# Input phase in three-tile steps, with Gram diagonals for the sums of squares, and a matrix build by chunks

## The chip, the cores and the metric

The kernel runs on the 8 cores of one Trainium2 chip, written directly as one instruction stream per engine with semaphores between them. Each core works on two sequences of its own, one after the other, and exchanges nothing with the others. The metric is the device time in microseconds (us) of the slowest core. TensorE is called PE here (its weight loads PEld), VectorE DVE, ScalarE ACT, GpSimd POOL and SyncE SP.

## The reference

For 16 sequences of 4096 tokens with 1024 features (4096 rows by D = 1024 columns each):

```python
x = x + 0.5 * ffn(layernorm(x))
x = x + attn(layernorm(x))
x = x + 0.5 * ffn(layernorm(x))

def ffn(x):                     # M = 64, INNER = 16
    s = x @ Win + bin_
    h = relu(s[..., None] * W1 + b1)          # (.., 64, 16)
    g = einsum('btmh,mh->btm', h, W2) + b2
    return g @ Wout + bout

def attn(x):                    # H = 16 heads of 64
    mq, mk = x @ Wq + bq, x @ Wk + bk
    q_w = softmax((mq @ Wqa + bqa) / 8, axis=tokens)
    pooled_q = sum over tokens of q_w * mq, by head
    k_w = softmax(((mk * pooled_q) @ Wka + bka) / 8, axis=tokens)
    pooled_k = sum over tokens of k_w * (mk * pooled_q), by head
    return (pooled_k * mq) @ Wt + bt + mq
```

## The kernel before

Tokens are on partitions in the array `xN_s` (32 blocks of 128 tokens) and features on partitions in `xT_s`. A tile `t` is 4 blocks, 512 tokens, so a sequence has NT = 8 tiles. NCH = 8 is the number of chunks of 128 features. `pb0` to `pb7` are the eight accumulation banks of 128 x 512 fp32. A sequence `si` has three phases.

**Phase A, the input phase**, applies the first ffn and prepares the attention's inputs. It never transposes the updated x: the projections of x onto 82 columns (`wa_s`: 64 ffn input columns, a column of ones for the mean, a column for a bias, 16 score columns) are made from the old x, and the contribution of the ffn output is added to them through small matrices (`wx_s`). Its software pipeline has a step k in which each engine does parts of different tiles:

- tile k: `turn` (PE transposes 4 blocks, 8 x 128 columns each, in sequence 0 alone; sequence 1 loads `xT_s` ready-made by DMA; it is done one tile ahead) and its copies to `xT_s` (blocks 0 and 2 on ACT, 1 and 3 on DVE, through `turned`, two banks); the projection (PE, 32 matmuls of 82 columns into pb4); the copies of its result (DVE, `xs_s` and `xwin_s`); the sum of squares of each token of x (ACT, 4 squares of 128 x 1024 with accumulation, "ss0"); the variance (`v_var0`, DVE), its Ln and Exp (ACT, L1093 and L1096), the scaled ffn input (DVE, `st_s`, L813) and its transpose `ffn_in` (PE L351, ACT L1103 into `sT_s`).
- tile k-1: `inner` (DVE L733, 16 tensor_scalar of 128 x 256, the hidden values `hbuf_s`), `ffn_sum` (PE L359, 16 matmuls of 256 columns into pb7, each waits for its hidden value) and `ffn_out` (ACT L1108 and L1110, into `gte_s`).
- tile k-2: `small_cols` (PE L422, then DVE L799 and L802); 8 matmuls of 512 columns with the ffn output (PE L433) and 8 adds to `xN_s` (DVE L826), through two banks, pb0 and pb1; the squares of the updated x (ACT, 4 of 128 x 1024, "ss1", each after two of the adds).
- tiles k-3 and k-4: second variance (DVE L761, L766), Ln and Exp, row `rib_s` (ACT), four row matmuls (PE L390) with their copy (ACT L1133), and `query_scores` (DVE L833).

Each engine does its parts in a fixed order, written out by hand, and waits at the head for its semaphore: whatever is behind it in that engine's stream waits too. The setup of the weights on DVE, a score-weight part (`score_weights`, PE, at step 1 of sequence 0; it needs `centred`, DVE L701) and `wt_columns` (step 6 of sequence 0) lie in the same streams.

**Phase B** takes the softmax over all tokens twice (from DVE L854) and pools, then builds a matrix of 1024 x 1090 for the sequence: DVE scales the 8 chunks of `r1_s` (L954, 128 x 1024, and L957, 66 more columns) and adds the identity to the diagonal blocks (L962); PE makes 24 units (c, g), each a sum over the 8 chunks (L545, 192 matmuls); ACT and DVE move them to `m_s`; PE makes 65 rows of `mg_s` from them (L554) and a bias row (L557).

**Phase C** makes the output with this matrix: products (L580, L583, L587), the third layernorm and ffn, the output DMA.

The order of phase A's step k on DVE before, as a sentence can say it: second variance of k-3; copies and variance of tile k; the two copies of the turned blocks; all 16 `inner`; small columns; `st_s`; the 8 adds of k-2; scores of k-3. On ACT: Ln and Exp of k-3, row copy, `ffn_in` of k-1, turned copies, Ln and Exp of k, four squares of tile k+1, `ffn_out`, four squares of k-2.

## Time and profile before

| what | value |
|---|---|
| median of the runs before | 997.02 us |
| lowest and highest of them | 995.63 and 1032.49 us |
| the profiled execution, its time | 997.43 us |
| its span on the slowest core (core 3) | 995.9 us |
| spans of the 8 cores | 987.2 to 995.9 us |
| mean granted TensorE clock of the cores | 0.80 to 0.812 of full |
| busy PE, DVE, ACT, POOL | 736.8, 558.4, 340.2, 29.4 us |

The profiled execution took 997.43 us, 1.5 us more than its longest span and 0.4 us above the median of the runs, so a sum made against the profile needs no correction of weight. Positions in it are us from the start of the span on core 3: sequence 0 has its phase A until 206, phase B until 327 and phase C until 536; sequence 1 has the three until 666, 788 and 996. Granted clock 1.00 means 2.4 GHz and 0.50 means 1.2 GHz; 0.7 is a mixture of the two over a stretch. No engine is busy all the time in phase A, where the change is mostly made.

### The profile page before, as it was taken

To read this page: it belongs to the slowest core of one execution; us is meant where nothing else is said; L and a number is where in the kernel's file an instruction comes from. 1 tells how busy PE (TensorE), PEld (TensorE's weight loads), DVE (VectorE), ACT (ScalarE), POOL (GpSimd) and SP (SyncE) were. 2 spreads that over 40 slices of the span, in tenths; PEclk is the share of its full clock that TensorE was granted. 3 is DMA by queue.
4 is the path that set the end of the run, shared out by engine and by line. 5 is a ranking of instruction groups with operands and counts; after the bars stand their busy time and mean duration, and the time that the engine had idled before them with its cause. 6 is when DMAs were issued, how large, how long until landed. Compare 5 with 4: busy or idle time off the path is not lost.

```text
span 995.9 us, 16564 instructions; the slowest of 8 cores (987.2 to 995.9 us)
## 1 busy us (share of the span) xinstructions
PE 736.8 (74%) x5262; PEld 366.8 (37%) x5262; DVE 558.4 (56%) x1532; ACT 340.2 (34%) x675; POOL 29.4 (3%) x41
## 2 busy tenths in 40 slices
PE   1367777545569999999975778745459999999995
PEld 1344354114234444444432433313324444444441
DVE  3557766642332366666665778753241256666666
ACT  1747874520001232222225888450001132222221
POOL 1100000000000000000000100000000000000000
PEclk9977777555569999999985665556559999999995
DMA  8999403806100506999989990002500002222224
GB/s 220 139 202 162 71 2 40 127 3 135 37 1 1 85 23 118 171 179 176 171 171 220 151 148 1 1 0 36 135 1 1 2 1 85 86 85 86 85 86 169
DMA packets 37448, 89.90 MB, mean 90 GB/s; under 512 B 3506, under 2 KB 11954, under 8 KB 36724
## 3 DMA queue, kind: packets, MB, share of 16 engines
q0 software_dynamic: 25632, 44.34, 32.1%
...
q8 instruction: 46, 0.75, 0.3%
...
## 4 chain that ended last, share of the span: by engine, by line
PE 63%; DVE 17%; issue 9%; ACT 6%; DMA 3%; DVEq 1%; ACTq 0%; POOL 0%; POOLq 0%; SPq 0%
PE pb L580 23%; PE pb L359 10%; PE pb L545 6%; DVE xN_s L826 6%; PE pb L596 3%; PE pb L587 3%; DVE hbuf_s L733 3%; PE pb L433 3%; DMA wxt_s<-woutT_l 2%; ACT junk_s L1088 2%; PE pb L465 2%; PE pb L583 2%; PE pb L523 1%; PE pb L490 1%; PE pb L408 1%
## 5 line engine op out<-in xcount | busy, mean ns | idle before, releaser
L1088 ACT ACTIVATE junk_s<-xN_s 128x1024 bf16<-128x1024 bf16 x192 | 202.9, 1057 | 255.3 <-DVE xN_s L983 219.1
L580 PE MATMUL pb<-m_s,xT_s 128*128 128x512 bf16 x1024 | 257.9, 380 | 1.2 <-DVE mg_s L973 1.2
L983 DVE SCALAR_TENSOR_TENSOR xN_s<-pb,stat_r,xN_s 128x512 bf16<-128x512 f32 x128 | 96.2, 751 | 135.1 <-PE pb L587 135.1
L359 PE MATMUL pb<-hbuf_s,w2d_s 128*128 128x256 bf16 x512 | 117.6, 311 | 35.3 <-DVE hbuf_s L733 35.0
L733 DVE TENSOR_SCALAR hbuf_s<-sT_s,inner_s,nb_s 128x256 bf16<-128x256 bf16 x512 | 136.7, 355 | 7.7 <-ACT sT_s L1103 7.5
L580 PEld LDWEIGHTS pb<-m_s,xT_s 128*128 128x128 bf16 x1024 | 95.9, 97 | 121.1 <-issue 13.4
L583 PE MATMUL pb<-m_s,xT_s 128*128 128x66 bf16 x512 | 99.0, 193 | 0.0
L826 DVE TENSOR_TENSOR xN_s<-pb,xN_s 128x512 bf16<-128x512 f32 x128 | 83.0, 688 | 12.6 <-PE pb L433 10.2
L359 PEld LDWEIGHTS pb<-hbuf_s,w2d_s 128*128 128x128 bf16 x512 | 50.0, 100 | 105.4 <-issue 98.2
L1037 DVE TENSOR_TENSOR r_s<-pb,xN_s 128x512 f32<-128x512 f32 x128 | 81.8, 683 | 6.5 <-PE pb L596 5.7
L433 PE MATMUL pb<-wx_s,gte_s 65*128 65x512 bf16 x128 | 63.0, 515 | 28.1 <-DVE xN_s L826 27.4
L545 PE MATMUL pb<-r_s 128*128 128x512 bf16 (+1 forms) x384 | 63.7, 329 | 14.0 <-DVE r_s L962 14.0
L583 PEld LDWEIGHTS pb<-m_s,xT_s 128*128 128x128 bf16 x512 | 49.3, 96 | 7.7
L587 PE MATMUL pb<-mg_s,gte_s 97*128 97x512 bf16 x128 | 48.4, 378 | 0.0
L1164 ACT ACTIVATE m_s<-pb 128x512 bf16<-128x512 f32 (+1 forms) x24 | 11.4, 474 | 105.7 <-PE pb L545 105.7
L545 PEld LDWEIGHTS pb<-r_s 128*128 128x128 bf16 x384 | 29.7, 99 | 48.0 <-issue 19.9
L371 PE MATMUL pb<-eyeb_s,xN_s 128*128 128x128 bf16 x256 | 24.0, 266 | 29.5 <-DVE eyeb_s L648 16.4
L596 PE MATMUL pb<-wx_s,go_s 64*128 64x512 bf16 x128 | 42.8, 424 | 3.7 <-ACT go_s L1110 2.6
L408 PE MATMUL pb<-wa_s,xT_s 128*128 128x82 bf16 (+1 forms) x512 | 36.6, 265 | 10.5 <-DVE st_s L813 4.7
L968 DVE CAST m_s<-pb 128x512 bf16<-128x512 f32 (+1 forms) x24 | 12.9, 537 | 52.2 <-PE pb L545 52.2
L433 PEld LDWEIGHTS pb<-wx_s,gte_s 65*128 65x128 bf16 x128 | 13.0, 103 | 71.3 <-issue 70.2
L408 PEld LDWEIGHTS pb<-wa_s,xT_s 128*128 128x128 bf16 x512 | 33.9, 141 | 14.3 <-issue 14.3
...
## 6 DMA issues: line engine op xcount, KB each, us to landing
...
```

Source lines behind the costliest of these rows:

```text
L359: e.matmul(pb[7][:, 0:256], w2d_s[:, h, :], h_s[:, (FI * f + h) % NHS, :], start=(h == 0), stop=(h == FI - 1)).then_inc(S["p_dg"], 1)
L408: mm = e.matmul(pb[4][:, b * NA:b * NA + ncol], xT_s[:, k, c, blk(b)], wa_s[:, c, 0:ncol], start=(c == 0), stop=(c == NCH - 1))
L433: e.matmul(pb[u % 2][:], gte_s[0:65, blk(4 * t + u // 2)], wx_s[0:65, half(u % 2)], start=True, stop=True).then_inc(S["p_x1"], 1)
L545: mm = e.matmul(pb[u % 4][:, 0:cs.stop - cs.start], r2_s[:, j, blk(c)], r1_s[:, j, cs], start=(j == 0), stop=(j == NCH - 1))
L580: e.matmul(out[:], xT_s[:, k, c, blk(b)], m_s[:, c, half(v)], start=(c == 0), stop=False)
L583: e.matmul(ext, xT_s[:, k, c, blk(b)], m_s[:, c, D:ME], start=(c == 0), stop=False)
L587: e.matmul(out[:], gte_s[:, blk(4 * k + b)], mg_s[:, half(v)], start=False, stop=True).then_inc(S["p_mm"], 1)
L733: e.tensor_scalar(out=h_s[:, n % NHS, :], in0=sT_s[:, f % 2, :], scalar1=inner_s[:, 0, h:h + 1], scalar2=nb1_s[:, h:h + 1], op0=ALU.mult, ...
L826: e.tensor_tensor(out=xN_s[:, b, half(u % 2)], in0=pb[u % 2][:], in1=xN_s[:, b, half(u % 2)], op=ALU.add).then_inc(S["v_x1"], 1)
L983: e.scalar_tensor_tensor(out=xN_s[:, nb, half(v)], in0=pb[pair + v][:], scalar=stats["r1"][:, nb:nb + 1], in1=xN_s[:, nb, half(v)], op0=AL ...
L1037: e.tensor_tensor(out=ob_s[:, slot, half(v)], in0=pb[pair + v][:], in1=xN_s[:, nb, half(v)], op=ALU.add).then_inc(S["v_x3"], 1)
L1088: e.activation(out=junk_s[:], in_=xN_s[:, nb, :], func=AF.Square, bias=0.0, scale=1.0, accum_out=stats[key][:, nb:nb + 1]).then_inc(S["s_s ...
```

## The change

Three things are changed.

1. **Phase A's step.** The order on PE, DVE and ACT is new (below). `add_ffn` uses a ring of 3 banks in sequence 0 and of 4 in sequence 1 (was 2). The hidden values are made in two halves, the adds in two halves of 4, the squares in two pairs, the turned blocks one by one through one bank, all copied by ACT (for tile 0 ACT and DVE share them as before). `ffn_sum` goes to the second half of pb6, so `ffn_in` has to wait for `ffn_out` of the tile before. The 4 first squares of a tile on ACT are gone: beside each of the 32 projection matmuls stands a second one of 128 columns, `xT_s` against itself (L406, into pb7); its diagonal is read by DVE with a mask multiply and accumulation, 4 instructions of 128 x 128 a tile (L807).
2. **Matrix build by chunks.** DVE now finishes chunk j (scaling, identity, the 66 columns) before chunk j+1, and PE does, chunk by chunk, the first 4 units and three bias-row matmuls; the other 20 units follow as before. The rows go to pb4 to pb6, `mg_s` to pb5 to pb7, and the wait for `mg_s` has moved into the first tile of phase C.
3. **Setup.** On DVE the bf16 identity and the centred input weights (`v_win`) come before the large memsets of `gte_s` and `mg_s`, which now stand behind the wait for the identity's DMA; the memset of row 64 and `wxt_s` are later; ACT makes its 8 row sums after the first two turned copies instead of at its start.

The ring, the new wait and the parts of PE's stream:

```diff
+    def ring(si):
+        return 3 if si == 0 else 4
...
-        def ffn_in(f):
+        def ffn_in(f, apart):
             e.wait_ge(S["v_st"], f + 1)
             e.wait_ge(S["s_sT"], f)
+            if not apart:
+                e.wait_ge(S["s_g"], 2 * f)
...
+        def projection(si, k):
...
+            e.wait_ge(S["v_pj"], 2 * q)
+            e.wait_ge(S["v_gr"], 4 * q)
...
+                    e.matmul(pb[4][:, b * NA:b * NA + ncol], xT_s[:, k, c, blk(b)],
+                             wa_s[:, c, 0:ncol], start=(c == 0), stop=(c == NCH - 1))
+                    mm = e.matmul(pb[7][:, blk(b)], xT_s[:, k, c, blk(b)], xT_s[:, k, c, blk(b)],
+                                  start=(c == 0), stop=(c == NCH - 1))
...
+        def add_ffn(si, t):
+            for u in range(8):
...
+                if 8 * t + u >= ring(si):
+                    e.wait_ge(S["v_x1"], n + 1 - ring(si))
...
             for k in range(NT + 4):
+                if 0 <= k - 2 < NT:
+                    add_ffn(si, k - 2)
                 if 0 <= k - 4:
+                    row_of(si, k - 4)
                 if 0 <= k - 1 < NT:
+                    ffn_sum(fidx(si, 0, k - 1), 0, 8, False)
+                if turning:
+                    turn(k + 1, 0)
+                if k < NT:
+                    projection(si, k)
+                if turning:
+                    turn(k + 1, 1)
+                    turn(k + 1, 2)
+                if 0 <= k - 1 < NT:
+                    ffn_sum(fidx(si, 0, k - 1), 8, FI, False)
                 if 0 <= k - 2 < NT:
+                    small_cols(si, k - 2)
+                if turning:
+                    turn(k + 1, 3)
+                if k < NT:
+                    ffn_in(fidx(si, 0, k), False)
```

The same for DVE:

```diff
+        def projected(si, t):
...
+                e.scalar_tensor_tensor(out=gj_s[:, b, :], in0=pb[7][:, blk(b)], scalar=1.0,
+                                       in1=eyef_s[:], op0=ALU.mult, op1=ALU.mult,
+                                       accum_out=stats["ss0"][:, nb:nb + 1]).then_inc(
+                    S["v_gr"], 1)
...
             for k in range(NT + 3):
+                if 0 <= k - 2 < NT:
+                    add_ffn(si, k - 2, 0, 4)
+                if 0 <= k - 1 < NT:
+                    inner(fidx(si, 0, k - 1), 0, 8)
                 if 0 <= k - 3:
+                    second_var(si, k - 3)
+                if 0 <= k - 2 < NT:
+                    add_ffn(si, k - 2, 4, 8)
+                if k < NT:
+                    projected(si, k)
+                if 0 <= k - 1 < NT:
+                    inner(fidx(si, 0, k - 1), 8, FI)
+                if k < NT:
+                    ffn_scaled(si, k)
+                if 0 <= k - 2 < NT:
+                    small_cols(si, k - 2)
+                if 0 <= k - 3:
+                    query_scores(si, k - 3)
```

And for ACT, where `ffn_in` of k-1 and the row copy come first and Ln, Exp and the row of k-3 lie at the dots:

```diff
+                if turning:
+                    turned_out(k + 1, 0)
...
+                if 0 <= k - 2 < NT:
+                    second_squares(si, k - 2, 0, 2)
+                if turning:
+                    turned_out(k + 1, 1)
+                if 0 <= k - 2 < NT:
+                    second_squares(si, k - 2, 2, 4)
+                if turning:
+                    turned_out(k + 1, 2)
+                if k < NT:
+                    ln_exp("t0", "r0", k, "v_var0", "s_ln0", "s_r0", si * NT + k)
+                if 0 <= k - 1 < NT:
+                    ffn_out(fidx(si, 0, t), gte_s[0:64, t * TT:(t + 1) * TT], False)
+                if turning:
+                    turned_out(k + 1, 3)
```

The first place is PE in a step of sequence 0's phase A (k = 5). `xN_s` by `eyeb_s` is a transpose of `turn`, `hbuf_s` by `w2d_s` is `ffn_sum`, `gte_s` by `wx_s` with 512 columns feeds an add. Before:

```order
L390 MATMUL pb<-eyeb_s,rib_s 1x128 [waits sem_s_ri,sem_s_rr,sem_v_xw]
L390 MATMUL pb<-eyeb_s,rib_s 1x128 x3
L408 MATMUL pb<-wa_s,xT_s 128x82 [waits sem_s_xt,sem_v_xt,sem_v_pj,sem_v_st]
L408 MATMUL pb<-wa_s,xT_s 128x82 x31
L351 MATMUL pb<-eyeb_s,st_s 128x128 [waits sem_v_st,sem_s_sT]
...
L422 MATMUL pb<-wx_s,gte_s 128x82 [waits sem_s_g,sem_s_rr]
L422 MATMUL pb<-wx_s,gte_s 128x82 x3
L359 MATMUL pb<-hbuf_s,w2d_s 128x256 [waits sem_s_g,sem_v_h]
L359 MATMUL pb<-hbuf_s,w2d_s 128x256 [waits sem_v_h] x15
L433 MATMUL pb<-wx_s,gte_s 128x512 [waits sem_v_x1] x8
```

and of the change, up to the head of the projection:

```order
L417 MATMUL pb<-wx_s,gte_s 128x512 [waits sem_s_g,sem_v_x1]
L417 MATMUL pb<-wx_s,gte_s 128x512 [waits sem_v_x1] x7
L435 MATMUL pb<-eyeb_s,rib_s 1x128 [waits sem_s_ri,sem_s_rr,sem_v_xw]
L435 MATMUL pb<-eyeb_s,rib_s 1x128 x3
L371 MATMUL pb<-hbuf_s,w2d_s 128x256 [waits sem_s_g,sem_v_h]
L371 MATMUL pb<-hbuf_s,w2d_s 128x256 [waits sem_v_h] x7
L385 MATMUL pb<-eyeb_s,xN_s 128x128 [waits sem_ld_xN6,sem_s_xt]
L385 MATMUL pb<-eyeb_s,xN_s 128x128 x7
L404 MATMUL pb<-wa_s,xT_s 128x82 [waits sem_s_xt,sem_v_xt,sem_v_pj,sem_v_gr,sem_v_st]
L406 MATMUL pb<-xT_s 128x128
```

The add matmuls have moved from the end of the step to its head, and the projection, which stood behind the row matmuls alone, now has half of the sums and a turned block between. The second place is DVE in the same step. `xN_s` is an add, `hbuf_s` a hidden value, `x2w_s,stat_ss` a diagonal. Before:

```order
L761 TENSOR_TENSOR stat_t<-xs_s 128x4 [waits sem_v_xw]
L766 SCALAR_TENSOR_TENSOR stat_t<-stat_t,stat_ss 128x4 [waits sem_v_t1,sem_s_sq]
L775 COPY xs_s<-pb 128x72 [waits sem_p_pj]
L777 CAST xwin_s<-pb 128x256
L780 TENSOR_TENSOR stat_t<-xs_s 128x4 [waits sem_v_pj]
L785 SCALAR_TENSOR_TENSOR stat_t<-stat_t,stat_ss 128x4 [waits sem_v_t0,sem_s_sq]
L749 COPY xT_s<-pb 128x8x128 [waits sem_p_xt] x2
L733 TENSOR_SCALAR hbuf_s<-sT_s,inner_s,nb_s 128x256 [waits sem_s_sT,sem_p_dg]
L733 TENSOR_SCALAR hbuf_s<-sT_s,inner_s,nb_s 128x256 [waits sem_p_dg] x15
L799 TENSOR_TENSOR xs_s<-pb,xs_s 128x72 [waits sem_p_wg1,sem_v_pj,sem_v_weff]
```

and now:

```order
L839 TENSOR_TENSOR xN_s<-pb,xN_s 128x512 [waits sem_p_x1] x3
L779 TENSOR_SCALAR hbuf_s<-sT_s,inner_s,nb_s 128x256 [waits sem_s_sT,sem_p_dg]
L779 TENSOR_SCALAR hbuf_s<-sT_s,inner_s,nb_s 128x256 [waits sem_p_dg] x7
L855 TENSOR_TENSOR stat_t<-xs_s 128x4 [waits sem_v_xw]
L859 SCALAR_TENSOR_TENSOR stat_t<-stat_t,stat_ss 128x4 [waits sem_v_t1,sem_s_sq]
L839 TENSOR_TENSOR xN_s<-pb,xN_s 128x512 [waits sem_p_x1] x4
L802 COPY xs_s<-pb 128x72 [waits sem_p_pj]
L807 SCALAR_TENSOR_TENSOR x2w_s,stat_ss<-pb,eyef_s 128x128 [waits sem_v_gr]
L807 SCALAR_TENSOR_TENSOR x2w_s,stat_ss<-pb,eyef_s 128x128 x3
...
L779 TENSOR_SCALAR hbuf_s<-sT_s,inner_s,nb_s 128x256 [waits sem_p_dg] x8
L827 TENSOR_TENSOR st_s<-pb,stat_r 128x2x2x64 [waits sem_s_r0,sem_p_tr]
```

Eight hidden values and the second variance now lie between the fourth and the fifth add, and the last four adds lie ahead of the projection's copies. The third place is ACT in the same step, of the change; L1174 copies a turned block, L1146 is a second square, L1151 and L1154 are Ln and Exp, L1167 and L1169 are `ffn_out`, L1161 is `ffn_in`:

```order
L1174 ACTIVATE xT_s<-pb 128x8x128 [waits sem_p_xt]
L1151 ACTIVATE stat_t<-stat_t,eps_s 128x4 [waits sem_v_var1]
L1154 ACTIVATE stat_r<-stat_t 128x4 [waits sem_s_ln1]
L1202 ACTIVATE rib_s<-stat_t 128x4
L1146 ACTIVATE junk_s,stat_ss<-xN_s 128x1024 [waits sem_v_x1,sem_s_sq] x2
L1174 ACTIVATE xT_s<-pb 128x8x128 [waits sem_p_xt]
L1146 ACTIVATE junk_s,stat_ss<-xN_s 128x1024 [waits sem_v_x1,sem_s_sq] x2
L1174 ACTIVATE xT_s<-pb 128x8x128 [waits sem_p_xt]
L1151 ACTIVATE stat_t<-stat_t,eps_s 128x4 [waits sem_v_var0]
L1154 ACTIVATE stat_r<-stat_t 128x4 [waits sem_s_ln0]
L1167 ACTIVATE gte_s<-pb,kap_s 64x256 [waits sem_p_dg]
L1169 ACTIVATE gte_s<-pb,kap_s 64x256
```

The Ln and Exp of tile k and `ffn_out` of tile k-1 now stand behind all four second squares and three turned copies.

## Rows read from the trace of the kernel before

**Rows 1.** The page's head.

```profile
span 995.9 us, 16564 instructions; the slowest of 8 cores (987.2 to 995.9 us)
```

**Rows 2.** Windows: stretch, length, busy PE, PEld, DVE, ACT, POOL, clock, DMA, GB/s.

```profile
43.00:207.00 164.00, 114.61 (x902) 64.76 (x899) 109.33 (x305) 105.10 (x205) 5.52 (x7) 0.70 0.63 100
118.76:136.43 17.67, 14.26 (x99) 7.80 (x98) 12.61 (x37) 14.05 (x28) 0.00 (x0) 0.70 0.00 1
327.00:536.00 209.00, 183.28 (x1072) 82.32 (x1072) 134.62 (x352) 56.73 (x112) 12.44 (x15) 0.95 0.76 144
536.00:666.00 130.00, 90.97 (x524) 42.03 (x524) 91.64 (x274) 91.42 (x191) 3.10 (x4) 0.58 0.45 77
602.52:617.42 14.90, 11.92 (x67) 5.26 (x66) 11.32 (x34) 12.01 (x26) 0.00 (x0) 0.61 0.01 2
```

**Rows 3.** Timeline, DVE: start, length, instruction, idle before; adds and each first softmax row.

```profile
85.16 3.93 DVE L826 TENSOR_TENSOR xN_s<-pb,xN_s 128x512 bf16<-128x512 f32 x6 [0.39 <-PE pb L433]
...
187.99 5.67 DVE L826 TENSOR_TENSOR xN_s<-pb,xN_s 128x512 bf16<-128x512 f32 x8 [0.42 <-PE pb L433]
...
206.48 1.11 DVE L854 TENSOR_REDUCE pm_s<-xs_s 128x16 f32<-128x512 f32 x1
...
559.63 3.93 DVE L826 TENSOR_TENSOR xN_s<-pb,xN_s 128x512 bf16<-128x512 f32 x6 [0.39 <-PE pb L433]
...
647.00 1.29 DVE L826 TENSOR_TENSOR xN_s<-pb,xN_s 128x512 bf16<-128x512 f32 x2 [0.71 <-PE pb L433]
...
665.69 1.11 DVE L854 TENSOR_REDUCE pm_s<-xs_s 128x16 f32<-128x512 f32 x1
```

**Rows 4.** Timeline, DVE, one step of sequence 0's phase A.

```profile
126.04 0.16 DVE L766 SCALAR_TENSOR_TENSOR stat_t<-stat_t,stat_ss 128x4 f32<-128x4 f32 x1 [1.19 <-ACT junk_s L1088]
...
130.96 4.18 DVE L733 TENSOR_SCALAR hbuf_s<-sT_s,inner_s,nb_s 128x256 bf16<-128x256 bf16 x16
...
135.51 0.44 DVE L813 TENSOR_TENSOR st_s<-pb,stat_r 128x256 bf16<-128x256 f32 x1
```

**Rows 5.** Timeline, PE, the same step.

```profile
122.66 1.19 PE L433 MATMUL pb<-wx_s,gte_s 65*128 65x512 bf16 x2 [0.35 <-DVE xN_s L826]
...
124.29 2.37 PE L408 MATMUL pb<-wa_s,xT_s 128*128 128x82 bf16 x32
...
126.66 1.91 PE L371 MATMUL pb<-eyeb_s,xN_s 128*128 128x128 bf16 x16
129.16 1.08 PE L371 MATMUL pb<-eyeb_s,xN_s 128*128 128x128 bf16 x16 [0.58 <-ACT xT_s L1116]
...
131.44 4.12 PE L359 MATMUL pb<-hbuf_s,w2d_s 128*128 128x256 bf16 x16 [1.05 <-DVE hbuf_s L733]
```

**Rows 6.** Timeline, ACT, the same step.

```profile
124.79 1.06 ACT L1088 ACTIVATE junk_s<-xN_s 128x1024 bf16<-128x1024 bf16 x1 [0.38 <-DVE xN_s L826]
...
128.00 1.02 ACT L1116 ACTIVATE xT_s<-pb 128x1024 bf16<-128x1024 bf16 x1
...
130.81 0.29 ACT L1093 ACTIVATE stat_t<-stat_t,eps_s 128x4 f32<-128x4 f32 x1
...
136.11 0.45 ACT L1108 ACTIVATE gte_s<-pb,kap_s 64x256 bf16<-64x256 f32 x1
```

**Rows 7.** Timeline, DVE and PE, the start of sequence 0.

```profile
48.13 5.39 DVE L701 TENSOR_SCALAR m_s<-r_s,wmean_s 128x1024 bf16<-128x1024 f32 x8
...
69.53 1.87 PE L340 MATMUL pb<-wa_s,xT_s 128*128 128x16 bf16 x64
```

**Rows 8.** Timeline, DVE and PE, the matrix build of sequence 1.

```profile
739.78 0.49 DVE L954 TENSOR_SCALAR r_s<-r_s,p_s 128x1024 bf16<-128x1024 bf16 x1 [0.18 <-DVE p_s L950]
...
744.54 1.17 DVE L962 TENSOR_TENSOR r_s<-r_s,eyeb_s 128x128 bf16<-128x128 bf16 x8
...
746.07 31.87 PE L545 MATMUL pb<-r_s 128*128 128x512 bf16 x192 [7.01 <-DVE r_s L962]
```

**Rows 9.** Timeline, DVE, phase B: a read of a bank with accumulation.

```profile
728.76 0.75 DVE L887 TENSOR_SCALAR_CACHE_REDUCE hbuf_s<-pb,sm_s 128x512 f32<-128x512 f32 x1
```

507 lines of the change are left out of this document (246 added, 261 removed).

## Prediction

> **What bounds the kernel now.** I began with the page's head [rows 1] and the windows by phase [rows 2]. The change leaves phase C as it is but for one wait; it bears on two input phases of 164 and 130 us and on the heads of two builds. In the windows the reader should see that no engine fills a step: in the 17.67 us step of sequence 0 PE is busy for 14.26, ACT 14.05, DVE 12.61, at a granted clock of 0.70; in sequence 1's step of 14.90 it is 11.92, 12.01 and 11.32 at 0.61. So a step is as long as a loop of waits, and sums of busy time decide nothing. Next I read the starts of the adds [rows 3]: 85.16 for tile 0 and 187.99 for tile 6 of sequence 0, six steps of 17.1 us; 559.63 and 647.00 in sequence 1, six of 14.6. Then the loop, engine by engine [rows 4 to 6]. PE: last add matmuls 122.66, projection 124.29 (2.37), turned blocks (1.91 for 16 matmuls, 1.08 for the next 16), sums 131.44 (4.12). DVE: the second variance waits 1.19 for a square, then come the copies; hidden values at 130.96 (4.18), `st_s` at 135.51. ACT: last second square 124.79 (start to start 1.24 with its accumulator read), turned copy 128.00 (1.02), Ln 130.81, then four first squares, and `ffn_out` at 136.11, whose end releases the next adds. The projection lies early in that loop and needs nothing of this step but pb4; the first squares are in the gap ACT has while DVE makes hidden values.
>
> **The step of sequence 0 after the change.** Zero is the start of its first add. DVE: four adds at 0.65 (two took 1.29 back to back in the trace; eight took 5.67 [rows 3], 0.71 each) = 2.6; eight hidden values at 4.18/16 = 0.26 [rows 4] bring it to 4.7; second variance 0.5, to 5.2; add u4 ends at 5.9. PE meanwhile has issued seven of eight add matmuls, for with three banks the eighth (u7) waits for add u4. Everything on PE is queued behind it: four rows 0.45, eight sums, the first turned block, the projection. PE idles some 3 us there. u7 goes at 6.05 and takes 0.45 (a pair takes 1.19 [rows 5], with a drain), rows to 7.0, sums 8 x 0.213 = 1.7 (256 columns at 1.2 GHz; 0.257 each in the row, paced by DVE), turned block 8 x 0.119 = 0.95 [rows 5]: the projection starts near 9.4. It now has 32 x (82 + 128) = 6720 columns: 5.6 us at 1.2 GHz, 2.8 at 2.4 by the columns. The old one took 2.37, 0.074 for 82 columns [rows 5], which is near 1.2 GHz; a block's 128 columns took 0.119 and, ahead of the second row, 0.067. I take 4.2, the middle, and keep both ends. End: 13.6. DVE finished its adds at 7.8, so it idles over 5 us; hidden values 8 to 16 stand behind the projection's copies though their inputs are there.
>
> After it ACT has the long tail: turned block 1 on PE 0.85 at the mixed pace, copy 1.0, two second squares 2.5, copy of block 2 0.9, Ln and Exp 0.5 [rows 6] = 5.75; then DVE's `st_s` 0.45 [rows 4], `ffn_in` on PE 0.4, the add matmul with its drain 0.6: 7.2 in all. `ffn_out` (0.45 and 0.47 with no gap [rows 6]) runs beside `st_s` and `ffn_in`. DVE's own tail is shorter: copies and four diagonals 2.1, eight hidden values 2.1, last sum and `ffn_out` 1.3. So the next first add comes at 13.6 + 7.2 = 20.8; I take 20.4, since the first of these pieces overlap by tenths at each hand-over. Against 17.1 that is +3.3, times six steps +20. Range of a step 19 (projection 2.8) to 22 (5.6), +11 to +29.
>
> A diagonal read has no row. From below 0.15 (128 x 128 bf16, the identity adds: 1.17 for eight [rows 8]), from above 0.75 (512 columns of a bank with accumulation [rows 9]); 0.3 is nearest to a quarter of the columns with a fixed part. Four of them: 0.6 to 3.0, taken 1.2. In sequence 0 half of an excess hides beside ACT's tail, as the tail starts from the projection's end through the turned block, and Ln needs the variance only 5.3 us later: nothing of 1.2, and nothing until some 4. The first squares removed (four of 1.24 a tile) were in ACT's gap or just behind DVE's 16 hidden values; their gain is inside the sums above, which have them out already. The new wait of `ffn_in` on `ffn_out` costs nothing: by the sums above `ffn_out` ends with `st_s`, within 0.2; were its hidden values late, each us would count.
>
> **Start of sequence 0.** Setup memsets of 3.5, 1 and 3.5 us move out of DVE's idle time to behind the identity's landing; centred weights move ahead of them, so turned copies start some 2 us later. Tile 0 and 1 each get a projection 2 to 3 us longer; tile 1's stands behind eight sums of tile 0, whose hidden values stand behind `centred` (5.39 [rows 7]). I put the end of the score weights (69.53 + 1.87 = 71.4 now [rows 7]) at 78.5. But tile 0's adds are then first in PE's stream, instead of after projection, turned blocks and sums of the next tile: first add at about 80 against 85.16. That is -5 (bounds -9 to 0, the second if the setup costs 5 more).
>
> **Ends of the input phases.** From tile 6's first add to the softmax reduction it is 18.5 us in sequence 0 and 18.7 in sequence 1 [rows 3]. After the change `ffn_out` of tile 7 is in ACT's stream behind tile 6's four squares, each waiting for its adds, four of which wait for the hidden values of tile 7: tile 7's adds come about 4 later than now. Then its four squares, which now run beside ring-of-two adds, are still a pair behind a split: another 1 to 4. I take +8 in sequence 0 and +5 in sequence 1 (four banks keep PE free of u7's wait for u4; no copies in the stream). Bounds: 0 and +10 each.
>
> **The step of sequence 1.** Ring of four: u7 needs add u3, at 2.6, so goes at 2.75; rows to 3.65, sums wait for hidden value 8 (4.7) and end at 5.1, projection 4.2 to 9.4 (to 8.0 or 10.8). DVE finished its adds at 7.8: copies and diagonals 2.1, hidden values 2.1, to 13.6. Last sum 0.3, `ffn_out` 0.14 + 0.95 + 0.14, `ffn_in` 0.3 or behind, add matmul 0.7: 15.6, against 14.6. +1.0 in six steps: +6; bounds 14.2 and 17.6, -2 to +18. Its first add gains 2 by standing ahead of the next projection, its end costs 5: sequence 1 in sum +9.
>
> **The builds.** Now DVE scales all chunks before PE starts: 739.78 to 746.07, with PE idle for 7.01 [rows 8]. By chunks the first is ready after 0.49 + 0.28 + 0.15 and hand-over, PE starts at about 741.2, and its seven matmuls of chunk 0 (four of up to 512 columns and three one-row ones) at cold clock take longer than DVE's 0.75 a chunk, so DVE stays ahead: -4.9. The same 24 row matmuls are only moved. The evacuation wait for the small rows before the output, 0.6, goes behind the first products: -0.6. Two builds: -11 (bounds -12 and -7, the second if PE, started on sparse work, stays longer at the low clock).
>
> **Sum.** Sequence 0: -5 + 20 + 8 = +23; sequence 1: +9; builds -11: +21 on the profiled 997.43, and 997.02 is the median, so 1018.
>
> At one place a rule of the Trainium skill speaks on the disputed length. The row first: 16 matmuls of 128 columns with their loads in 1.08 us, 0.067 a pair [rows 5]. "TensorE: Matmul & The Clock Gate", section "Back-to-back issue gap", puts a sustained stream of load and matmul pairs at 128 columns at about 81 ns each. By that rule the 64 pairs of a projection would take 5.2 us even at the high clock, a micro-second more a tile than I take, and the sum would be about 1033; the row speaks against so long a pair at the high clock.
>
> **Rivals.** (a) The denser stream lifts the clock and it stays up: for, 0.95 in phase C, where PE is busy 183 of 209 us [rows 2]; against, 0.70 and 0.61 in the input phases and a PE idle for 3 us before, and some 3 after, each projection. Projection 2.8, sums and turned blocks at half: steps 17.0 in sequence 0 and 14.5 in sequence 1, so -1 with start and end, +1, -11: 986. This is the case on the other side, not slower, decided by whether the projection rows come out under about 3.2 us. 0.17. (b) Both projections cold and long, 5.2 to 5.6 (by the low clock, or by the pace of the weight loads, two for each 82 + 128 columns): +8 in sequence 0, +12 in sequence 1: 1038. 0.15. The second way is the rule of the Trainium skill above. (c) Diagonal reads at 0.6 instead of 0.3: +1.2 a tile in sequence 1, whose DVE is the loop, 8 tiles +10, and the start +2: 1030. 0.08. (d) The hold on u7 is smaller than I think because sums and rows are not needed early; then sequence 0 costs +10 instead of +20: 1008; I count it to the forecast's band. Forecast, 1005 to 1028: 0.60.
>
> **How the numbers follow.** Range 994 to 1037: it leaves out the lower half of (a) and the upper half of (b). A measurement of this kernel can tell about 2%, 20 us: faster than 977 0.05 (only (a) with builds and starts better than their bounds), within 0.40 (most of (a) and the forecast's half below 1017), slower 0.55.
>
> **What would show it.** In the changed trace: L417's eighth matmul idle about 3 us on DVE in sequence 0, none in sequence 1; L404 and L406 together 4.2 us a tile; DVE idle for them 5 us; L1151 of tile k 5 us after the projection's end; first adds at 80 and then every 20.4 us, 15.6 in sequence 1; the build's first L545 counterpart some 1.5 us after the first scaling. The prediction is wrong if projections take under 3.2 or over 5 us, or if the tail behind them on ACT is under 5 us.

## The result, and the profile after the change

| what | before | after |
|---|---|---|
| median of the runs | 997.32 us | 1034.57 us |
| lowest | 995.63 us | 1033.76 us |
| profiled execution | 997.43 us | 1034.05 us |
| its span, slowest core | 995.9 us | 1032.5 us |
| busy PE, DVE, ACT | 736.8, 558.4, 340.2 | 767.6, 558.7, 279.7 us |

The ratio of after to before is 1.0383 (95% interval 1.0363 to 1.0404): the change made the kernel slower by 37 us. A few runs of a kernel fall into a slower state that adds some per cent, like the 1032.49 us among those before, and the ratios leave them out. The forecast was 1018 and its range, 994 to 1037, holds the time, but 16 us are missing between them, and they have to be found.

The head of the page of the changed kernel:

```profile
span 1032.5 us, 17569 instructions; the slowest of 8 cores (1025.1 to 1032.5 us)
PE 767.6 (74%) x5774; PEld 398.0 (39%) x5774; DVE 558.7 (54%) x1646; ACT 279.7 (27%) x561; POOL 29.3 (3%) x41
```

ACT's work fell by 60 us and the kernel's time grew by 37 us: its total of busy time did not decide. The windows of the changed kernel, with the columns of [rows 2]; first the two input phases' six steps, then one step of each:

```profile
83.00:206.00 123.00, 89.55 (x807) 56.25 (x805) 72.05 (x252) 61.57 (x117) 1.77 (x2) 0.74 0.34 53
582.00:678.50 96.50, 76.54 (x581) 44.08 (x580) 71.10 (x250) 43.84 (x98) 1.45 (x2) 0.69 0.40 63
122.02:142.20 20.18, 14.84 (x132) 9.30 (x130) 11.91 (x42) 10.84 (x21) 0.00 (x0) 0.75 0.00 1
630.52:646.64 16.12, 12.84 (x99) 7.51 (x98) 11.94 (x43) 7.59 (x18) 0.00 (x0) 0.71 0.01 2
```

The starts of adds and of the softmax's first reduction on DVE, which answer to [rows 3] (tile 0, tile 6, softmax, for each sequence):

```profile
83.46 2.48 DVE L839 TENSOR_TENSOR xN_s<-pb,xN_s 128x512 bf16<-128x512 f32 x4 [1.12 <-PE pb L417]
...
205.91 2.48 DVE L839 TENSOR_TENSOR xN_s<-pb,xN_s 128x512 bf16<-128x512 f32 x4 [0.90 <-PE pb L417]
...
233.59 1.11 DVE L909 TENSOR_REDUCE pm_s<-xs_s 128x16 f32<-128x512 f32 x1
...
582.12 2.48 DVE L839 TENSOR_TENSOR xN_s<-pb,xN_s 128x512 bf16<-128x512 f32 x4 [2.27 <-PE pb L417]
...
678.48 2.48 DVE L839 TENSOR_TENSOR xN_s<-pb,xN_s 128x512 bf16<-128x512 f32 x4 [0.97 <-PE pb L417]
...
702.52 1.11 DVE L909 TENSOR_REDUCE pm_s<-xs_s 128x16 f32<-128x512 f32 x1
```

Cut at these points, at the first product of each output phase, at the last output add of sequence 0 and at the span's end, the two spans give a table that adds up to the difference of 36.6 us:

| stretch | before | after | difference | forecast |
|---|---|---|---|---|
| start to first add | 85.2 | 83.5 | -1.7 | -5 |
| six steps, sequence 0 | 102.8 | 122.5 | +19.6 | +20 |
| tile 6's first add to softmax | 18.5 | 27.7 | +9.2 | +8 |
| pooling and build, sequence 0 | 120.8 | 113.3 | -7.5 | -5.5 |
| output phase, sequence 0 | 209.1 | 212.7 | +3.6 | 0 |
| to sequence 1's first add | 23.3 | 22.6 | -0.7 | -2 |
| six steps, sequence 1 | 87.4 | 96.4 | +9.0 | +6 |
| tile 6's first add to softmax | 18.7 | 24.0 | +5.3 | +5 |
| pooling and build, sequence 1 | 122.3 | 118.8 | -3.5 | -5.5 |
| output phase, sequence 1 | 207.9 | 211.2 | +3.3 | 0 |

**The step of sequence 0.** On DVE, from first add at 122.02 (it answers to [rows 4]):

```profile
122.02 2.48 DVE L839 TENSOR_TENSOR xN_s<-pb,xN_s 128x512 bf16<-128x512 f32 x4 [0.54 <-PE pb L417]
...
124.42 2.13 DVE L779 TENSOR_SCALAR hbuf_s<-sT_s,inner_s,nb_s 128x256 bf16<-128x256 bf16 x8
...
126.90 2.48 DVE L839 TENSOR_TENSOR xN_s<-pb,xN_s 128x512 bf16<-128x512 f32 x4
135.29 0.23 DVE L802 COPY xs_s<-pb 128x72 f32<-128x72 f32 x1 [5.90 <-PE pb L406]
135.44 0.28 DVE L807 SCALAR_TENSOR_TENSOR x2w_s<-pb,eyef_s 128x128 bf16<-128x128 f32 x1
...
137.03 2.13 DVE L779 TENSOR_SCALAR hbuf_s<-sT_s,inner_s,nb_s 128x256 bf16<-128x256 bf16 x8
```

On PE, which answers to [rows 5]:

```profile
127.74 0.59 PE L417 MATMUL pb<-wx_s,gte_s 65*128 65x512 bf16 x1 [2.51 <-DVE xN_s L839]
...
128.78 1.89 PE L371 MATMUL pb<-hbuf_s,w2d_s 128*128 128x256 bf16 x8
...
131.31 0.28 PE L404 MATMUL pb<-wa_s,xT_s 128*128 128x82 bf16 x1
...
135.02 0.61 PE L385 MATMUL pb<-eyeb_s,xN_s 128*128 128x128 bf16 x8
```

And on ACT, beside the projection and behind it, which answers to [rows 6]:

```profile
131.61 1.02 ACT L1174 ACTIVATE xT_s<-pb 128x1024 bf16<-128x1024 bf16 x1 [2.08 <-PE pb L385]
...
135.73 1.02 ACT L1174 ACTIVATE xT_s<-pb 128x1024 bf16<-128x1024 bf16 x1 [0.23 <-PE pb L385]
...
136.65 1.05 ACT L1146 ACTIVATE junk_s<-xN_s 128x1024 bf16<-128x1024 bf16 x1
...
138.94 1.00 ACT L1174 ACTIVATE xT_s<-pb 128x1024 bf16<-128x1024 bf16 x1
139.84 0.28 ACT L1151 ACTIVATE stat_t<-stat_t,eps_s 128x4 f32<-128x4 f32 x1
...
140.33 0.45 ACT L1167 ACTIVATE gte_s<-pb,kap_s 64x256 bf16<-64x256 f32 x1
```

Read together: the eighth add matmul waits 2.51 us for the fifth add, behind it rows, sums and a turned block, the projection from 131.31 to 135.02, while DVE does nothing for 5.90 us; then a copy, two squares, a copy, Ln and Exp, `ffn_out`, and the next first add at 142.20. That is 20.18 us behind the add that began this step. ACT's chain begins with the copy of turned block 0 at 131.61, which does not need the projection, and from there ACT works almost without a pause: it waits only 0.23 us for turned block 1, which PE makes when the projection is done. So the projection sets the end of this step by 0.23 us, and behind it stands ACT's own chain.

### The profile page after: what moved, and what is told of

Its sections match the earlier page's. It is cut to its first block, busy times and chain, and to the rows that moved or that the text cites. A ratio compares the mean times of both kernels' runs of the same rounds, so it can differ in the third digit from the quotient of the medians.

```text
span 1032.5 us, 17569 instructions; the slowest of 8 cores (1025.1 to 1032.5 us)
## 1 busy us (share of the span) xinstructions
PE 767.6 (74%) x5774; PEld 398.0 (39%) x5774; DVE 558.7 (54%) x1646; ACT 279.7 (27%) x561; POOL 29.3 (3%) x41
## 4 chain that ended last, share of the span: by engine, by line
PE 66%; DVE 15%; issue 11%; ACT 4%; DMA 3%; DVEq 1%; ACTq 0%; SPq 0%
PE pb L624 22%; PE pb L371 8%; PE pb L595 5%; PE pb L417 4%; DVE hbuf_s L779 4%; PE pb L406 4%; PE pb L642 3%; PE pb L633 3%; PE pb L404 2%; PE pb L501 2%; DMA eyef_s<-eye_l 2%; PE pb L579 2%; PE pb L627 2%; PE pb L559 1%; PE pb L526 1%
## 5 line engine op out<-in xcount | busy, mean ns | idle before, releaser
L624 PE MATMUL pb<-m_s,xT_s 128*128 128x512 bf16 x1024 | 262.5, 385 | 0.0
L1146 ACT ACTIVATE junk_s<-xN_s 128x1024 bf16<-128x1024 bf16 x128 | 135.0, 1054 | 239.0 <-DVE xN_s L1040 231.7
L371 PE MATMUL pb<-hbuf_s,w2d_s 128*128 128x256 bf16 x512 | 114.7, 316 | 45.1 <-DVE hbuf_s L779 44.9
L839 DVE TENSOR_TENSOR xN_s<-pb,xN_s 128x512 bf16<-128x512 f32 x128 | 79.5, 682 | 18.9 <-PE pb L417 18.9
L404 PE MATMUL pb<-wa_s,xT_s 128*128 128x82 bf16 (+1 forms) x512 | 64.0, 226 | 5.5 <-DVE r_s L1094 4.7
L406 PE MATMUL pb<-xT_s 128*128 128x128 bf16 x512 | 63.9, 251 | 0.0
L404 PEld LDWEIGHTS pb<-wa_s,xT_s 128*128 128x128 bf16 x512 | 57.5, 116 | 7.3 <-issue 7.0
L406 PEld LDWEIGHTS pb<-xT_s 128*128 128x128 bf16 x512 | 58.2, 117 | 0.3
L385 PE MATMUL pb<-eyeb_s,xN_s 128*128 128x128 bf16 x256 | 24.2, 253 | 36.8 <-DMA xN_s<-xN 13.6
L595 PE MATMUL pb<-r_s 128*128 128x512 bf16 (+1 forms) x320 | 48.6, 313 | 0.0
L1174 ACT ACTIVATE xT_s<-pb 128x1024 bf16<-128x1024 bf16 x30 | 30.6, 1021 | 54.7 <-PE pb L385 54.6
```

The costliest lines, as they stand in the source:

```text
L371: e.matmul(sums, w2d_s[:, h, :], h_s[:, (FI * f + h) % NHS, :], start=(h == 0), stop=(h == FI - 1)).then_inc(S["p_dg"], 1)
L404: e.matmul(pb[4][:, b * NA:b * NA + ncol], xT_s[:, k, c, blk(b)], wa_s[:, c, 0:ncol], start=(c == 0), stop=(c == NCH - 1))
L406: mm = e.matmul(pb[7][:, blk(b)], xT_s[:, k, c, blk(b)], xT_s[:, k, c, blk(b)], start=(c == 0), stop=(c == NCH - 1))
L595: mm = e.matmul(pb[u % 4][:, 0:cs.stop - cs.start], r2_s[:, j, blk(c)], r1_s[:, j, cs], start=(j == 0), stop=(j == NCH - 1))
L624: e.matmul(out[:], xT_s[:, k, c, blk(b)], m_s[:, c, half(v)], start=(c == 0), stop=False)
L1146: e.activation(out=junk_s[:], in_=xN_s[:, nb, :], func=AF.Square, bias=0.0, scale=1.0, accum_out=stats[key][:, nb:nb + 1]).then_inc(S["s_s ...
```

## The experiments

Each ran beside the kernel before on the same chip; ratios are to that.

**1. The change without the Gram part.** The squares go where ACT now idles (behind `ffn_in`); 64 matmuls of a projection become 32 again, the diagonal reads go.

```diff
-                    mm = e.matmul(pb[7][:, blk(b)], xT_s[:, k, c, blk(b)], xT_s[:, k, c, blk(b)],
-                                  start=(c == 0), stop=(c == NCH - 1))
...
                 if 0 <= k - 1 < NT:
                     ffn_in(fidx(si, 0, k - 1))
+                if k + 1 < NT:
+                    first_squares(si, k + 1)
```

> The changed kernel with the Gram matmuls and diagonal reads taken out and four squares of x per tile (1.24 us each) put on ACT right behind ffn_in, where ACT now waits 6.6 us in sequence 0 and 3.8 in sequence 1. Theory 1 (the Gram part costs its projection time on the loop of both sequences, the rest of the loss is order): the projection falls from 3.8 to about 2.4 us and the DVE reads of 0.9 go, so a step of sequence 1 falls from 16.1 to about 14 us and of sequence 0 from 20.4 to 18.5 to 19; the kernel about 25 us faster than the change, still not faster than before. Rival (the order alone sets the loss, the Gram part is hidden): steps within 0.5 us of the change, time within 8 us of it.

Measured: 1015.1 us, ratio 1.018 (1.0159 to 1.0201), so 20 us less than the change (1.0383). Steps in sequence 1 fell from 16.1 to 13.6 us (577.2 to 658.8 for six), under the 14.6 of before; in sequence 0 only from 20.4 to 19.9. DVE's adds of two tiles in sequence 1 of this kernel:

```profile
617.91 2.48 DVE L833 TENSOR_TENSOR xN_s<-pb,xN_s 128x512 bf16<-128x512 f32 x4 [1.04 <-PE pb L417]
...
622.79 2.48 DVE L833 TENSOR_TENSOR xN_s<-pb,xN_s 128x512 bf16<-128x512 f32 x4
...
631.54 0.69 DVE L833 TENSOR_TENSOR xN_s<-pb,xN_s 128x512 bf16<-128x512 f32 x1 [1.04 <-PE pb L417]
```

The theory held for sequence 1. In sequence 0, where 18.5 to 19 was expected, it held for about a third. This kernel's trace shows why; PE, then ACT:

```profile
134.59 2.39 PE L406 MATMUL pb<-wa_s,xT_s 128*128 128x82 bf16 x32
```

```profile
134.89 1.02 ACT L1168 ACTIVATE xT_s<-pb 128x1024 bf16<-128x1024 bf16 x1 [2.08 <-PE pb L388]
...
138.68 1.01 ACT L1168 ACTIVATE xT_s<-pb 128x1024 bf16<-128x1024 bf16 x1
```

The projection takes 2.39 us instead of 3.7, but ACT comes to the copy of turned block 1 only at 138.68, 1.7 us after the projection's end. Counted from the step's first add, ACT's copy of turned block 0 begins 9.6 us in, in both kernels (125.31 to 134.89 here, 122.02 to 131.61 in the change), and ACT's chain from there to the end of `ffn_out` is about as long (9.3 and 9.7 us). From the step's first add to the first copy of the projection's result it is 1.5 us less, and from there to the next add 1.5 us more. So in sequence 0 the Gram matmuls are nearly covered by ACT's chain, and in sequence 1, which has no turned blocks, they are on the loop with 2.5 us a step. The new order, with four banks and without Gram, is the better one in sequence 1; the Gram part turned that gain into a loss. The first add of sequence 1 comes 17.2 us after sequence 0's last output add instead of 22.6; that of sequence 0 comes 4.4 us later than in the change (87.83).

**2. Adds in five and three.**

```diff
-                    add_ffn(si, k - 2, 0, 4)
+                    add_ffn(si, k - 2, 0, 5)
...
-                    add_ffn(si, k - 2, 4, 8)
+                    add_ffn(si, k - 2, 5, 8)
```

> The changed kernel with DVE's adds split 5 and 3 instead of 4 and 4, so that the fifth add, for which the eighth add matmul waits in sequence 0 with its three banks, comes before the hidden values. Theory 1 (PE's hold of 2.5 us on that add is on the loop): the hold vanishes and a step of sequence 0 falls from 20.4 by 1.5 to 2.5 us, some 12 us in all; sequence 1, with four banks and no such hold, does not gain. Rival (the hold is covered, as ACT's squares set the end): steps of sequence 0 within 0.4 us.

Measured: 1025.39 us, ratio 1.028 (1.0261 to 1.0299), 10 us less than the change. Six steps of sequence 0 took 109.3 instead of 122.5 us, 2.2 each; sequence 1's grew from 16.1 to 17.0. PE in this kernel's sequence 0:

```profile
119.58 2.98 PE L417 MATMUL pb<-wx_s,gte_s 65*128 65x512 bf16 x5 [0.58 <-DVE xN_s L839]
122.48 0.59 PE L435 MATMUL pb<-eyeb_s,rib_s 128*1 128x128 bf16 x4
```

The five matmuls run through where one stood apart with 2.51 us of idle before it, and the rows start 3.7 us after the group's first add (118.74) instead of 6.2 (128.26 behind 122.02 in the changed kernel). The hold on the third bank is shown, at nearly its full length.

**3. ACT's order.**

```diff
                 if turning:
                     turned_out(k + 1, 1)
-                if 0 <= k - 2 < NT:
-                    second_squares(si, k - 2, 2, 4)
                 if turning:
                     turned_out(k + 1, 2)
...
                 if turning:
                     turned_out(k + 1, 3)
+                if 0 <= k - 2 < NT:
+                    second_squares(si, k - 2, 2, 4)
```

> The changed kernel with ACT's order changed alone: the copies of turned blocks 1 and 2, Ln and Exp of tile k, ffn_out and block 3 now come before the second pair of second squares. Theory 1 (ACT's tail of copy, two squares, copy, Ln and Exp, 5.75 us behind the projection, ends the step of sequence 0): two squares of 1.24 leave the tail, a step falls by 1 to 2.5 us until DVE's hidden values and ffn_out end it; sequence 1 unchanged to half a us. Rival (DVE's tail of copies, diagonals and hidden values is as long): steps within 0.4 us.

Measured: 1032.59 us, ratio 1.0345 (1.0329 to 1.0361). The six steps of sequence 0 took 122.4 us against 122.5, the time that the rival forecast, but not by its cause. ACT, with the two squares out of its tail, in this kernel's step from 122.03 to 142.41:

```profile
124.47 0.46 ACT L1161 ACTIVATE sT_s<-pb,chan_s 128x256 bf16<-128x256 f32 x1
...
138.41 1.02 ACT L1174 ACTIVATE xT_s<-pb 128x1024 bf16<-128x1024 bf16 x1 [0.85 <-PE pb L385]
...
140.48 0.47 ACT L1167 ACTIVATE gte_s<-pb,kap_s 64x256 bf16<-64x256 f32 x1 [0.57 <-PE pb L371]
```

and on DVE and PE at the head of the same step:

```profile
125.10 2.13 DVE L779 TENSOR_SCALAR hbuf_s<-sT_s,inner_s,nb_s 128x256 bf16<-128x256 bf16 x8 [0.59 <-ACT sT_s L1161]
```

```profile
128.42 0.59 PE L417 MATMUL pb<-wx_s,gte_s 65*128 65x512 bf16 x1 [3.18 <-DVE xN_s L839]
```

The edit did shorten the tail: from the copy of the projection's result to the next first add it is 6.3 us, against 6.9 in the change (this step and the next). There it stops, as `ffn_out` now waits 0.57 for the sums, whose hidden values stand behind the projection's copies on DVE. But the two squares have not gone away. They now run at the head of the next step, ahead of ACT's copy for `ffn_in`, which comes at 124.47 instead of at about the first add; DVE's hidden values wait 0.59 for it, the fifth add comes 0.7 us later, and PE's hold on it grows from 2.51 to 3.18. The head is 0.7 to 0.8 us longer. So the 0.6 us won behind the projection were paid back ahead of it; that the two are equal is a coincidence, and no proof that the two tails are of one length. Beyond the steps, the end of sequence 0's phase gained 2.8 us.

**4. The build by chunks alone**, on the kernel before.

```diff
+            for j in range(NCH):
+                e.wait_ge(S["v_T"], 2 * NCH * si + 2 * (j + 1))
+                for u in range(4):
...
-                e.tensor_copy(out=mg_s[0:65, cs], in_=pb[g][0:65, 0:cs.stop - cs.start]).then_inc(
+                e.tensor_copy(out=mg_s[0:65, cs], in_=pb[5 + g][0:65, 0:cs.stop - cs.start]).then_inc(
```

> The kernel before with the build by chunks alone. Theory 1: PE's first build matmul starts some 5 us earlier, each build and the row evacuation save about 5.5, 11 us in all: 986. Rival (the extra low-clock stretch at the start of the build, or the output phase, gives it back): within 4 us of before.

Measured: 990.95 us, ratio 0.9926 (0.991 to 0.9942), 7.4 us less than before, between theory and rival. Its two pooling and build stretches are 10.2 us shorter than before's (113.5 and 119.4 against 120.8 and 122.3), its output phases 3.0 and 1.6 longer, 212.1 and 209.5. By the table as well as here, sequence 0 gains some 7 us and sequence 1 some 3, where the same edit should give the same: the difference lies in the pooling ahead of the first scaling, which no edit touches (in the changed kernel 69.8 and 75.4 us, before 72.5 and 74.1). The build in the changed kernel, which answers to [rows 8]; DVE, then PE:

```profile
777.89 0.48 DVE L1010 TENSOR_SCALAR r_s<-r_s,p_s 128x1024 bf16<-128x1024 bf16 x1 [0.18 <-DVE p_s L1005]
```

```profile
779.25 1.50 PE L579 MATMUL pb<-r_s 128*128 128x512 bf16 x4 [0.33 <-DVE r_s L1015]
```

PE starts 1.36 us after the first scaling, not 6.29. From PE's start to the first product it is 42.1 us in both sequences, and 42.0 before. So one build gives 4.8 us.

**5. The output phase's gap closed**, on the changed kernel: an edit in a phase that the change leaves alone.

```diff
-                    ffn_sum(fidx(si, 1, k - 1), 0, FI, True)
+                    ffn_sum(fidx(si, 1, k - 1), 0, 8, True)
                 if k < NT:
-                    products(si, k, 3)
+                    products(si, k, 3, (0,))
+                if 0 <= k - 1 < NT:
+                    ffn_sum(fidx(si, 1, k - 1), 8, FI, True)
+                if k < NT:
+                    products(si, k, 3, (1,))
```

> The changed kernel with one edit in the output phase, which the change had not touched: PE makes 8 of a tile's 16 sums, then the first half of the fourth product, then the other 8 sums, then the second half. Theory (the output phase, 3.6 and 3.3 us longer after the change with the same 24.25 us steps, loses this in stretches of 3 to 4 us at clock 0.5 that begin while PE works through the gap of 0.94 us and the slow second eight sums): without that gap no such stretch appears between the first and the last step, and each of 16 tiles loses the gap as well, so the kernel is 18 to 32 us faster than the change. Rival (the dips come from elsewhere, the sums' pace is DVE's and the gap only moves): dips stay, steps stay at 24 us, time within 8 us of the change.

Measured: 1006.59 us, ratio 1.0071 (1.0052 to 1.009), 31 us less than the change. The output phases fell to 199.4 and 194.8 us, from 212.7 and 211.2. What stood there in the changed kernel, PE in its sequence 1, and the clock in windows of 2 us:

```profile
900.21 1.05 PE L371 MATMUL pb<-hbuf_s,w2d_s 128*128 128x256 bf16 x8
902.20 2.06 PE L371 MATMUL pb<-hbuf_s,w2d_s 128*128 128x256 bf16 x8 [0.94 <-DVE hbuf_s L779]
904.12 3.45 PE L624 MATMUL pb<-m_s,xT_s 128*128 128x512 bf16 x8
```

```profile
902.00:904.00 2.00, 1.80 (x8) 0.71 (x8) 1.84 (x8) 0.00 (x0) 0.00 (x0) 1.00 0.64 260
904.00:906.00 2.00, 2.00 (x7) 0.77 (x7) 0.00 (x0) 0.94 (x2) 0.00 (x0) 0.57 0.01 2
906.00:908.00 2.00, 2.00 (x8) 0.72 (x7) 0.00 (x0) 0.00 (x0) 0.00 (x0) 0.58 0.00 0
```

PE has a gap, works through eight sums at DVE's pace, and then is at the low clock for a while: eight products of 512 columns take 3.45 us where they take 1.89 elsewhere. With the sums split (experiment 5's kernel) PE shows:

```profile
907.03 1.05 PE L371 MATMUL pb<-hbuf_s,w2d_s 128*128 128x256 bf16 x8
907.91 1.89 PE L624 MATMUL pb<-m_s,xT_s 128*128 128x512 bf16 x8
909.86 1.22 PE L371 MATMUL pb<-hbuf_s,w2d_s 128*128 128x256 bf16 x8
```

No gap, no slow sums. A step of the output phase falls from 24.25 to about 22.4 us, and that is most of the gain; the low stretches are the rest. In windows of 2 us over both output phases up to the last tile, no core of this kernel goes below 0.98. The kernels without the split all have such stretches, and always at this place of a tile's step. In sequence 1, up to the last tile, each of the eight cores of the changed kernel has one (four have another in the last tile), in experiment 1's kernel six of eight, in experiment 4's two, and in the kernel before none. In sequence 0, with the last tile, the kernel before has one on each of its eight cores too, and the changed kernel two or three. This is the one of the kernel before on its slowest core, in the last tile:

```profile
507.00:509.00 2.00, 1.73 (x7) 0.72 (x8) 0.90 (x4) 0.50 (x2) 0.30 (x1) 0.78 0.62 220
509.00:511.00 2.00, 2.00 (x6) 0.76 (x5) 0.00 (x0) 0.44 (x1) 0.75 (x1) 0.50 1.01 126
```

**6. Setup in the order of before**, on the changed kernel (its hunks on DVE's and ACT's setup undone).

```diff
+        e.memset(gte_s[64:96, :], 0.0)
+        e.memset(mg_s[64:96, :], 0.0)
...
-                row_sums()
```

> The changed kernel with the setup on DVE and ACT in the order of before. Theory (the setup's order is hidden behind the first tile's landing and the score weights, so it explains nothing of the missing gain at the start): first add within 1.5 us of the change's 83.5, time within 4 us. Rival (the memsets behind the identity's landing delay the first turned copies and the whole pipeline): first add 3 to 5 us earlier, time 3 to 5 us less.

Measured: 1032.16 us, ratio 1.0322 (1.0298 to 1.0347), 6 us less than the change by the ratios (their intervals lie 1.6 us apart at the nearest). The first add comes at 80.62 instead of 83.46, the rival's 3 us:

```profile
80.62 1.89 DVE L839 TENSOR_TENSOR xN_s<-pb,xN_s 128x512 bf16<-128x512 f32 x3 [1.12 <-PE pb L417]
```

DVE's first copy of a turned block is at 37.84 in this kernel and at 41.71 in the changed one. The other 3 us of the ratio are not explained by a stretch of the input phase; the output phases of this trace are 0.9 and 1.6 us shorter.

**7. Gram alone**: order, rings and setup of before, with the Gram part, what it needs (the sums in the second half of pb6, and with them the wait of `ffn_in` on `ffn_out`) and the build by chunks.

```diff
+                    mm = e.matmul(pb[7][:, blk(b)], xT_s[:, k, c, blk(b)], xT_s[:, k, c, blk(b)],
+                                  start=(c == 0), stop=(c == NCH - 1))
...
-                        square(sq_end["a", si, k + 1] - 4 + b, 4 * (k + 1) + b, "ss0")
```

> Order, rings and setup of before in both input phases, with the Gram matmuls and diagonal reads in place of the first squares (sums in the second half of bank 6, as in the change), and the matrix build by chunks. Theory (the Gram part is on the loop in either order, by the projection's growth and the diagonal reads): in the order of before ffn_in stands behind the projection, so a step of sequence 1 grows from 14.6 by 1.5 to 2.5 us and one of sequence 0 from 17.1 by 1 to 2; the kernel 25 to 35 us over the build by chunks alone. Rival (only the change's order puts the Gram part on the loop; before, ACT's squares were the longer branch and their removal pays for it): steps within 0.5 us of before, kernel within 8 us of the build by chunks alone.

Measured: 1030.04 us, ratio 1.0307 (1.0282 to 1.0331), 38 us over the build by chunks alone (0.9926). Steps: 16.6 us in sequence 1, 19.3 in sequence 0. So the Gram part with what it needs costs more in the order of before than in the new one, 38 us against 20. Against the build alone, 14 us lie in the six steps of sequence 0 and 11 in those of sequence 1; in the new order (the change against experiment 1) it was 3 and 15. The first add of sequence 0 is at 90.5, that of sequence 1 31.4 after the last output add, 7 and 9 us later than with the build alone (83.8 and 22.6), and in the new order the two starts together cost 1. That `ffn_in`, queued behind the longer projection on PE, is the cause, is argued from the order and not shown.

**8, 9 and 10. A mixture**: setup and sequence 0's input phase as before, sequence 1's in the new order without Gram and with ACT's squares behind `ffn_out`, build by chunks; then with the split sums of experiment 5; then with two of the last tile's squares ahead of the row copy.

```diff
             for k in range(NT + 4):
+                if si == 0:
...
+                    if k < NT:
+                        projection(si, k)
+                    if 0 <= k - 1 < NT:
+                        ffn_in(fidx(si, 0, k - 1), True)
...
+                    if k == NT + 1:
+                        second_squares(si, k - 2, 0, 2)
```

> A mixture: setup and sequence 0's input phase in the order of before, sequence 1's input phase in the change's order without the Gram part (first squares on ACT behind ffn_in) and with the second pair of second squares behind ffn_out, matrix build by chunks. Theory (order and Gram are separate: the order gains where there are four banks and no turned blocks): sequence 1's step 13.6 us, against 14.6 before and 16.1 in the change, its phase some 8 us shorter than before; 980 to 986. Rival (the shorter phase only moves the waits to its end): 988 to 992, as the build by chunks alone.

> The mixture with the split sums of the output phase in both sequences. Theory: the two gains add, 16 gaps of 0.94 us and the slow sums behind them go, steps of 24.25 fall to about 22.5: 950 to 965. Rival (the output phase's step is held by something else, DVE or the output DMA): steps at 23.8 or more, 975 or above.

> The mixture with split sums, and in the last step of sequence 1's input phase ACT takes the first two squares of the last tile before the row copy and Ln and Exp of the tile before. Theory (the end of the input phase is long because ACT starts the last tile's squares only after the row copy, which waits behind eight add matmuls): the end falls from 24.0 by 2 to 3 us, all else equal. Rival (adds set the squares' pace): no change.

Measured: 986.31 us, ratio 0.9864 (0.9844 to 0.9884); 958.72 us, 0.9589 (0.9571 to 0.9607); 956.57 us, 0.9568 (0.9536 to 0.9599). The first met its theory less than in full: sequence 1's steps are 13.4 us, but its end stayed at 24.0. The second holds the largest gain, output phases of 201.8 and 194.6 us. The third took that end to 21.6 in its trace; its interval overlaps the one before, so only the trace shows it. The last variance of its input phase and the square it waits for (the softmax's first reduction follows at 646.27):

```profile
644.71 0.16 DVE L866 SCALAR_TENSOR_TENSOR stat_t<-stat_t,stat_ss 128x4 f32<-128x4 f32 x1 [1.34 <-ACT junk_s L1171]
```

The last two beat both kernels, the one before by 4%.

## Why the prediction came out as it did

The direction was right, and so were the ring's hold in sequence 0 and the Gram part on the loop of sequence 1; the forecast was 16 us short, and some of its terms met the time by luck. The time is above the forecast's own band, which ended at 1028. It is within the range because this was stretched to 1037 for half of rival (b), which did not come. By the table, 6.9 of the missing 16 us are the two output phases, 3.3 the start of sequence 0, 3.0 the step of sequence 1; the small rest lies in the ends and in sequence 1's start.

**The output phase was taken as unchanged: it was +6.9 us.** "The change leaves phase C as it is but for one wait" is true of the code and false of the time. Its steps in sequence 1 are 24.25 us in both kernels, but in the changed one stretches at clock 0.5 lie between them, 1.7 us each (900.52 to 910.91 between two output adds that are 8.7 apart elsewhere). In sequence 1 its slowest core has two, the second in the last tile, where the kernel before has none: that is the 3.3 us. In sequence 0 it has two where the kernel before has one; that is 2 of the 3.6 us, and the other 1.6 lie in the last outputs and are open. Experiment 4's slowest core has two and one (its output phases are 3.0 and 1.6 us longer), without any change in the input phase's order, and experiment 5 removes them with the gap. Why there are more of them in the changed kernels than before, with the same PE stream at the same pace, is open: what differs is only when the phase starts and what ran ahead of it. They belong to the run as a whole and not to a line of the change.

**The start of sequence 0: -1.7 and not -5.** The working put the first add at 80; it is at 83.5. Experiment 6 gives 80.6 with the old setup, so the term that was too small is the setup: it was put at some 2 us for the turned copies, and its row says 3.9 (41.71 against 37.84), of which 2.8 arrive at the first add. The score weights show the same lateness: put at 78.5, they end at 81.9 (80.07 + 1.87).

**The step of sequence 0: +19.6 for +20.** By its steps: fifth add begun at 4.88 (5.2), eighth matmul issued at 5.72 (6.05), projection start 9.3 (9.4; the terms that it is added up from give 9.65), end 13.1 (13.6), the tail 7.1 (7.2). The idle of PE was 2.51 (3), that of DVE 5.90 (over 5). Experiment 2 shows the hold. What failed is the place of the projection: the working put it on the loop at its full length, with ACT's tail starting from its end. In the trace ACT's chain starts ahead of it, with turned block 0, and waits 0.23 us for it. Experiment 1 shows what that means: a projection 1.3 us shorter takes 0.5 us off the step. That the sum came out is luck, in so far as the two meet within 0.23 us. The lower end of the step's range, 19 with a projection of 2.8, could not have come that way. "DVE's own tail is shorter" held, by 0.6 us in experiment 3, where 5.5 against 7.2 was put down.

**The step of sequence 1: +1.5 and not +1.0.** Projection start 5.3 (5.1), end 9.5 (9.4), hidden values done at 13.4 (13.6), and then 2.7 us to the next add instead of 2.0. A part of this is an addition: 13.6 and the terms 0.3, 0.14 + 0.95 + 0.14 and 0.7 give 15.8, and 16.1 with `ffn_in`'s 0.3, not 15.6. The other part is the wait of `ffn_in` on `ffn_out`, which the working put at nothing. In this step of the changed kernel:

```profile
645.03 0.47 ACT L1169 ACTIVATE gte_s<-pb,kap_s 64x256 bf16<-64x256 f32 x1
...
645.65 0.37 PE L361 MATMUL pb<-eyeb_s,st_s 128*128 128x128 bf16 x2 [0.84 <-ACT gte_s L1169]
645.88 1.44 PE L417 MATMUL pb<-wx_s,gte_s 65*128 65x512 bf16 x3
```

`st_s` was there at 644.35, but `ffn_out` ended at 645.50, 1.15 us later and not "within 0.2". The add matmul needs `ffn_out` too, so what the wait adds is only that `ffn_in` now goes between them, 0.23 us (645.65 to 645.88).

**The rest.** A diagonal read goes every 0.21 us, so four take 0.84 where 1.2 was taken (0.6 to 3.0 were the bounds). The projection took 3.7 us in sequence 0 and 4.2 in sequence 1 (635.85 to 640.05), for 4.2; it begins at one level of the clock and ends at the other. The ends were +9.2 and +5.3 for +8 and +5. PE's start came 1.36 us behind the first scaling for 1.5, which is the -4.9 of the working at both builds. The -0.6 for the row evacuation did not come: from PE's start to the first product it is 0.1 us more than before. A likely reason, not tested, is that PE stays longer at clock 0.50 after its early start (until about 784.8, 5.5 us, against 4.4 us from 746.07 before), which was the working's own worry. The builds so give -9.6, and the -11.0 of the table meets the -11 by luck: the pooling ahead of them, 2.8 us shorter in sequence 0 and 1.3 longer in sequence 1, gave the rest.

**The rivals.** (a) failed by its own condition: projections over 3.2 us, mean clock 0.74 and 0.69 in the six steps, higher than before, yet not high throughout. (b) asked for 5.2 to 5.6 us and failed, though its 1038 is nearest to the time. (c) failed, the reads were cheaper. (d) failed: of the hold of 2.51 us, 2.2 counted.

On the pace of load and matmul pairs the rule of the Trainium skill ("TensorE: Matmul & The Clock Gate", "Back-to-back issue gap") gave 81 ns each at 128 columns, and from it the estimate of 5.2 us a projection; at the high clock the trace has a pair of one 82 and one 128 column matmul every 0.092 us (133.07, 133.16, 133.26 for L404), 0.046 for each matmul, so the measurement decides against it here.
